# Step tables and the first projection of a two-layer graph network brought into one block

### What does this kernel compute?

```python
edge_index = jnp.stack([src, dst])
h = jnp.maximum(_layernorm(x, axis=-1), 0.0)
x = x + _L0_gnn_ref(h, edge_index, edge_attr_64, ...)   # GATv2, 4 heads of 32, then a graph norm
h = jnp.maximum(_layernorm(x, axis=-1), 0.0)
x = x + _L1_gnn_ref(h, edge_index, ...)                 # GAT, 8 heads of 16

# in _L0_gnn_ref
xl = (x @ Wl + bl).reshape(n, HEADS, C)
xr = (x @ Wr + br).reshape(n, HEADS, C)
ee = (eattr @ We).reshape(-1, HEADS, C)
msg = xl[src_a] + xr[dst_a] + ee
score = jnp.einsum('ehc,hc->eh', jax.nn.leaky_relu(msg, NEG_SLOPE), att)
# softmax over the edges of each destination, weighted sum of xl[src_a], graph norm, relu
```

### What does the change do?

One function, `prepare`, takes the place of `step_tables` and of the first layer's `load_weights` and `project`; the second layer keeps its own. All engines work in one block, on both jobs in turns.

- The nodes also come transposed from the host (`xT`). A matmul with (identity - 1/128) takes the mean away, ACT clips the result into `hT` and squares it, a one-column matmul sums the squares. One over the standard deviation is applied behind the projection, to its product: by DVE, with the bias added, for the table's half, and by ACT for the other.
- The bias of the right weights (`br`) is no longer added to `xr`. It is row 64 of the edge weights `we`, against a constant row of ones in `attrT` (and in the merge's `meanT`).
- The neighbour's key is read by an address shifted by one in the tile `keyx`; only each step's first and last key travel through memory. The key itself is destination + 1, or zero outside of the window. Resets are not sent through memory and back.
- Each chunk of 128 steps is gathered as soon as it is counted, and is waited for alone.
- There are three banks for the product instead of two.
- Semaphores are cleared by SyncE at the start of the edge stage and given to later stages.

```diff
         @block.gpsimd
         def _(pool):
...
-            pool.wait_ge(vec, FOUND)
             for c in range(KC):
+                pool.wait_ge(vec, COUNTED[c] + 1)
                 pool.indirect_dma_start(dstr[:, c, :], None, io.dst_rows,
-                                        bass.IndirectOffsetOnAxis(group_i[:, c:c + 1], 0)).then_inc(rows_dst, 16)
+                                        bass.IndirectOffsetOnAxis(group_i[:, c:c + 1], 0)).then_inc(rows_dst[c], 16)
+            for a, b in STORES:
+                pool.wait_ge(staged, b)
+                pool.dma_start(lay.table[a * P:b * P, :].rearrange("(w p) d -> p w d", p=P), stage[:, a:b, :]).then_inc(stored, 16)
+            pool.wait_ge(stored, 16 * len(STORES))
...
             sp.dma_start(lasts_i[:, :], bc(io.dst_lasts, P, GROUPS)).then_inc(loaded, 16)
...
+                sp.dma_start(att[:, :], bc(io.att, P, D)).then_inc(weights_in, 16)
+                sp.dma_start(both[:, 0:H, 0:C], by_head(io.wl)).then_inc(weights_in, 16)
+                sp.dma_start(both[:, H:2 * H, 0:C], by_head(io.wr)).then_inc(weights_in, 16)
+                sp.dma_start(bl[0:1, :, 0:C], by_head(io.bl)).then_inc(weights_in, 16)
+                sp.dma_start(t.we[0:DE, :, 0:C], by_head(io.we)).then_inc(weights_in, 16)
+                sp.wait_ge(zeroed, 1)
+                sp.dma_start(t.we[DE:DE + 1, :, 0:C], by_head(io.br)).then_inc(weights_in, 16)
+                sp.dma_start(t.src_k[:, :], io.src_cols).then_inc(tabs_in, 16)
 
                 sp.wait_ge(vec, FOUND)
                 sp.dma_start(io.tab_i[0, :].rearrange("(c p) -> p c", p=P), group_i[:, :]).then_inc(tabs_out, 16)
                 sp.dma_start(io.tab_i[1, :].rearrange("(c p) -> p c", p=P), win_i[:, :]).then_inc(tabs_out, 16)
                 sp.dma_start(io.tab_n[0, :].rearrange("(c p) -> p c", p=P), need[:, :]).then_inc(tabs_out, 16)
...
-                sp.wait_ge(vec, KEYED)
-                sp.dma_start(steps_of(io.keys, 1), key[:, :, :]).then_inc(keys_out, 16)
-                sp.dma_start(io.keys[0:1].rearrange("(a b) -> a b", a=1), tail[0:1, 0:1]).then_inc(keys_out, 16)
-                sp.wait_ge(keys_out, 32)
-                sp.dma_start(prev[:, :, :], steps_of(io.keys)).then_inc(keys_in, 16)
+                sp.dma_start(io.key_lasts[0:1].rearrange("(a b) -> a b", a=1), tail[0:1, 0:1]).then_inc(ends_out, 16)
+                sp.dma_start(io.key_firsts[KP:KP + 1].rearrange("(a b) -> a b", a=1), tail[0:1, 1:2]).then_inc(ends_out, 16)
+                sp.wait_ge(tabs_out, 48)
+                for row, table in ((t.groups, io.tab_i[0:1, :]), (t.wins, io.tab_i[1:2, :]), (t.need, io.tab_n[0:1, :])):
...
+                sp.wait_ge(vec, KEYED[-1])
+                sp.dma_start(column(io.key_lasts, 1), keyx[:, :, GE]).then_inc(ends_out, 16)
+                sp.dma_start(column(io.key_firsts, 0), keyx[:, :, 1]).then_inc(ends_out, 16)
...
+                sp.wait_ge(ends_out, 64)
+                sp.dma_start(keyx[:, :, 0], column(io.key_lasts, 0)).then_inc(ends_in, 16)
+                sp.dma_start(keyx[:, :, GE + 1], column(io.key_firsts, 1)).then_inc(ends_in, 16)
...
                 sp.wait_ge(vec, RESET)
-                sp.dma_start(steps_of(io.resets), reset[:, :, :]).then_inc(resets_out, 16)
-                sp.dma_start(io.resets[KP * GE:KP * GE + P].rearrange("(a b) -> a b", a=1), tail[0:1, :]).then_inc(resets_out, 16)
-                sp.wait_ge(resets_out, 32)
-                sp.dma_start(after[:, :, :], steps_of(io.resets, 1)).then_inc(resets_in, 16)
-
-                sp.wait_ge(resets_in, 16)
                 rows = io.resets_r.rearrange("(c p j) e -> p c j e", p=P, j=GS)
-                for c in range(KC):
-                    sp.dma_start(rows[:, c, :, 0:P], reset[:, c, :].rearrange("p (j e) -> p j e", e=P)).then_inc(rows_out, 16)
-                    sp.dma_start(rows[:, c, :, P:P + 1], after[:, c, :].rearrange("p (j e) -> p j e", e=P)[:, :, P - 1:P]).then_inc(rows_out, 16)
+                for j in range(GS):
+                    sp.dma_start(rows[:, :, j, :], rx[:, :, j * P:j * P + P + 1]).then_inc(rows_out, 16)
                 sp.wait_ge(vec, SUMMED)
...
+            def keep_bias():
+                dve.wait_ge(spread, 2)
+                dve.tensor_copy(bias[:, :], out[2][:, 0:RW]).then_inc(spread, 1)
+                dve.wait_ge(spread, 3)
+
+            def spreads(g):
+                w = windows_of(g)
+                dve.wait_ge(var_made, w.stop)
+                dve.tensor_scalar(var[:, w], var_ps[:, w], 1.0 / D, EPS, ALU.mult, ALU.add).then_inc(var_kept, 1)
+                dve.wait_ge(rooted, g + 1)
+                dve.reciprocal(std[:, w], std[:, w]).then_inc(inverted, 1)
+                dve.wait_ge(inverted, g + 1)
+
+            def stage_rows(q):
+                for w in quad(q):
+                    dve.wait_ge(made, w + 1)
+                    dve.scalar_tensor_tensor(stage[:, w, :], out[w % 3][:, 0:RW], std[:, w:w + 1], bias[:, :],
+                                             ALU.mult, ALU.add).then_inc(staged, 1)
+
+            def make_keys(c):
+
+                dve.wait_ge(rows_dst[c], 16)
+                step(dve.tensor_scalar(rel[:, c, :], dstr[:, c, :], shift[:, c:c + 1], None, ALU.subtract), False)
+                step(dve.tensor_scalar(node[:, c, :], dstr[:, c, :], 1.0, None, ALU.add))
+                step(dve.scalar_tensor_tensor(inside[:, c, :], rel[:, c, :], float(P - 1), rel[:, c, :], ALU.subtract, ALU.mult))
+                step(dve.scalar_tensor_tensor(keyx[:, c, 1:GE + 1], inside[:, c, :], 0.0, node[:, c, :], ALU.is_le, ALU.mult), False)
+                assert n[0] == KEYED[c]
+
+            def compare():
+                dve.wait_ge(vec, KEYED[-1])
+                step(dve.tensor_tensor(rx[:, :, 1:GE], keyx[:, :, 2:GE + 1], keyx[:, :, 1:GE], ALU.not_equal))
+                step(dve.tensor_scalar(rx[:, :, 1:GE], rx[:, :, 1:GE], -BIG, None, ALU.mult), False)
+
+            def compare_ends():
+                dve.wait_ge(ends_in, 32)
+                step(dve.tensor_tensor(rx[:, :, 0:GE + 1:GE], keyx[:, :, 1:GE + 2:GE], keyx[:, :, 0:GE + 1:GE], ALU.not_equal))
+                step(dve.tensor_scalar(rx[:, :, 0:GE + 1:GE], rx[:, :, 0:GE + 1:GE], -BIG, None, ALU.mult))
+                assert n[0] == RESET
+
+            def sum_resets():
+                for i in range(2):
+                    step(dve.tensor_reduce(sums[:, i, :, :], rx[:, :, i:GE + i].rearrange("p c (j e) -> p c j e", e=P), AX, ALU.add), False)
...
+            count_steps()
+            make_weights()
+            keep_bias()
+            spreads(0)
+            stage_rows(0)
+            stage_rows(1)
             for c in range(KC):
-                step(dve.tensor_scalar(before[:, :], ends_at[:, :], step_no[:, c:c + 1], 0.0, ALU.is_lt, ALU.add,
...
+                make_keys(c)
+            compare()
+            stage_rows(2)
+            stage_rows(3)
+            spreads(1)
+            compare_ends()
+            sum_resets()
+            for q in range(4, 8):
+                stage_rows(q)
+            spreads(2)
+            for q in range(8, QUADS):
+                stage_rows(q)
...
+            def square(q):
+                act.wait_ge(centred, q + 1)
+                wide = (quad(q).stop - quad(q).start) * P
+                act.activation(hT[:, columns(q)], xc[q % 2][:, 0:wide], ACT.Relu)
+                if q >= 2:
+                    act.wait_ge(var_made, quad(q - 2).stop)
+                act.activation(sq[q % 2][:, 0:wide], xc[q % 2][:, 0:wide], ACT.Square).then_inc(squared, 1)
+
+            def root(g):
+                act.wait_ge(var_kept, g + 1)
+                act.activation(std[:, windows_of(g)], var[:, windows_of(g)], ACT.Sqrt).then_inc(rooted, 1)
+
+            def keep_rows(q):
+                act.wait_ge(inverted, group_of(q) + 1)
+                for w in quad(q):
+                    act.wait_ge(staged, w + 1)
+                    act.activation(lay.dst_table[:, w * RW:(w + 1) * RW], out[w % 3][:, RW:2 * RW], ACT.Copy,
+                                   scale=std[:, w:w + 1]).then_inc(kept, 1)
+
...
+            for i, (a, b) in enumerate(PARTS):
+                act.dma_start(xT[:, a * P:b * P], io.xT[:, a * P:b * P]).then_inc(x_in[i], 16)
+            for q in range(QUADS):
+                square(q)
+                if q >= AHEAD:
+                    keep_rows(q - AHEAD)
+                if q in ROOTS:
+                    root(ROOTS[q])
+            for i in range(KC):
+                keep_turned(i)
+            root(2)
+            for q in range(QUADS - AHEAD, QUADS):
+                keep_rows(q)
+            for i in range(KC, 2 * KC):
+                keep_turned(i)
 
...
+            def centre(q):
+                for i, (a, b) in enumerate(PARTS):
+                    if a == quad(q).start:
+                        pe.wait_ge(x_in[i], 16)
+                if q >= 2:
+                    pe.wait_ge(squared, q - 1)
```

(211 more changed lines are left out.)

63 lines of the change are left out of this document (22 added, 41 removed).

### Where does the old version spend its time?

How to read it: one execution, slowest core, us unless ns; L and a number is a source line. 1 busy time by engine, 2 the same in 40 slices (tenths; PEclk the granted TensorE clock), 3 DMA queues, 4 the chain that set the end, 5 groups by cost and what they waited for, 6 DMA issues and landing times. The chain is left out here.

```text
span 4736.9 us, 106814 instructions
## 1 busy us (share of the span) xinstructions
PE 3380.3 (71%) x22363; PEld 2906.7 (61%) x22364; DVE 3329.3 (70%) x10061; ACT 2878.0 (61%) x8314; POOL 3191.1 (67%) x3427
## 2 busy tenths in 40 slices
PE   0498998889888998899743666666665666666661
PEld 0287888778777887888622555555554555555551
DVE  2588888888888888888775555555555555555657
ACT  0187777777777777777412766666666666666660
POOL 0177777777777777777301777777777777777771
PEclk9799999999999999999865678777778777777875
DMA  4244444444444444444213222222222222222223
GB/s 63 72 115 110 112 110 109 111 109 110 110 110 109 111 110 109 110 110 110 61 49 88 60 59 59 59 59 59 58 60 59 60 59 59 59 59 59 59 59 88
DMA packets 455422, 391.14 MB, mean 83 GB/s; under 512 B 307634, under 2 KB 397590, under 8 KB 455226
## 3 DMA queue, kind: packets, MB, share of 16 engines
q0 software_dynamic: 108096, 239.02, 22.8%
q1 hardware_dynamic: 347130, 150.41, 12.6%
HBM read 373.02 MB, written 16.11 MB: 82 GB/s over the span
## 5 line engine op out<-in xcount | busy, mean ns | idle before, releaser
L705 POOL DMA_INDIRECT gatv_rows<-table,gatv_idx x1614 | 1579.3, 978 | 484.2 <-issue 446.8
L705 POOL DMA_INDIRECT gat_rows<-table,gat_idx x1614 | 1536.0, 952 | 483.4 <-issue 446.9
L887 PE MATMUL gatv_msg<-we,gatv_attrT 128*128 128x132 f32 x3540 | 744.3, 292 | 109.5 <-ACT gatv_hotT L805 69.6
L929 PE MATMUL gatv_agg<-gatv_val,gatv_hot 128*128 128x201 f32 x3540 | 708.2, 336 | 11.5 <-DVE acc L1136 10.2
L929 PE MATMUL gat_agg<-gat_val,gat_hot 128*128 128x144 f32 x3540 | 705.8, 350 | 1.2 <-DVE acc L1136 1.2
L889 PE MATMUL gatv_msg<-xr,gatv_hotT 128*128 x3540 | 690.8, 277 | 0.0
L887 PEld LDWEIGHTS gatv_msg<-we,gatv_attrT 128*128 128x128 f32 x3540 | 535.9, 190 | 194.4 <-ACT gatv_hotT L805 87.9
L929 PEld LDWEIGHTS gat_agg<-gat_val,gat_hot 128*128 128x128 f32 x3540 | 638.0, 249 | 5.3 <-issue 2.1
L805 ACT ACTIVATE gat_hotT<-gat_hotT_ps 128x384 bf16<-128x384 f32 x590 | 283.6, 481 | 572.5 <-PE gat_hotT_ps L864 571.5
L787 ACT ACTIVATE gat_hot<-iota,gat_place 128x128 f32<-128x128 f32 x1770 | 577.6, 390 | 69.9 <-PE gat_agg L929 59.2
L810 ACT ACTIVATE gatv_mes<-gatv_mes 128x384 f32<-128x384 f32 x590 | 308.2, 522 | 493.9 <-DVE gatv_mes L997 466.8
(11 more groups left out here) (289 smaller groups left out, 5823.9 us busy)
## 6 DMA issues: line engine op xcount, KB each, us to landing
gatv_attrT<-in_attrT SPq DMA_DIRECT2D x590, 96.0 KB
gatv_val<-in_attr SPq DMA_DIRECT2D x590, 96.0 KB
gatv_rows<-table,gatv_idx POOLq DMA_INDIRECT x1614
gat_rows<-table,gat_idx POOLq DMA_INDIRECT x1614
gat_res<-resets_r SPq DMA_DIRECT2D x118, 60.5 KB
gatv_res<-resets_r SPq DMA_DIRECT2D x118, 30.2 KB
table<-gatp_stage SPq DMA_DIRECT2D x7, 476.0 KB, 3.1
gatm_own<-table POOLq DMA_DIRECT2D x7, 476.0 KB, 4.3
```

The source lines that it names most:

```text
L705: pool.indirect_dma_start(rows[:, at:at + RW], None, lay.table, bass.IndirectOffsetOnAxis(idx[slot // HALF][:, slot % HALF * GS + j:slot % ...
L887: pe.matmul(out, attrT[q][:, j * P:(j + 1) * P], t.we[:, :, :].rearrange("k h r -> k (h r)"), start=True, stop=False)
L929: ins = pe.matmul(agg[q % 2][:, 0:VW], hot[c.slot][:, s, :], val[c.slot][:, s, :], start=j == 0, stop=j == GS - 1)
```

### How fast was the old version?

| what | before |
|---|---|
| median of 3 runs | 4735.04 us (4731.56 to 4737.31) |
| the profiled execution: its time, its span | 4738.53 us, 4736.9 us |
| busy share of the span: PE, DVE, ACT, POOL | 71%, 70%, 61%, 67% |
| granted TensorE clock over the span | 0.857 |
| moved by DMA | 391.14 MB, 83 GB/s |

### Faster or slower?

Run time went down by 2.4%.

The changed kernel takes 4618.22 us (median of 4 runs, 4615.24 to 4619.89), the kernel before beside it 4733.3 us: a ratio of 0.9758, 95% interval 0.9742 to 0.9773, or 115 us less.

What follows compares the result with a forecast made beforehand. The stage ahead of the first edge loop was taken as a series of waits, no engine full. Edge stage near 105 us instead of 216.65, 111 us less, about 2 us given back: 4735 - 109 = 4626 us, range 4604 to 4650.

Steps and rivals of the forecast that it cites:

- The gather still sets the pace: Ahead of the edge loop: destination-row gather, issued some 4 us earlier but beside 3.2 MB of nodes, landed near 48 us.
- Keys and compare about 5 us: In the step tables, after the gather lands: making the keys and comparing them cost about 5 us.
- Ends compared and sums near 70 us: At the end of the step tables: done near 70 us, since only 640 keys at either end travel.
- 16 windows staged by then, 35 us from there: In the projection: 16 of 49 windows staged near 70 us, the rest done for an edge stage start near 105 us.
- 33 windows at 0.6 us, 20 us: In the projection: the other 33 windows at about 0.6 us (matmul 584 ns, three banks, shared copies) take 20 us.
- transposes of 5 us each, partly behind them: Ahead of the edge stage: transposes of rel and last, about 5 us each, partly behind the 33 windows.
- the last store and the block's end 4 us: Just ahead of the edge stage: the last store and the end of the block take 4 us.
- Ones rows and cleared semaphores give back 2 us: Cost of the change: the ones rows and the cleared semaphores give back about 2 us of the gain.
- The other side, a lower clock of the loop: First edge loop: granted clock 0.99 to about 0.92 stretches PE work some 130 us, about 4755 us; chance of slower 0.02.

### Why was the prediction right?

The main cause of the measured 115 us: the work ahead of the first edge loop ends at 104.01 us instead of 216.65 us, 112.64 us earlier, and the loops behind it run as before (2110 us of the first loop hold 1897 us of PE work against 1893, at a granted clock of 0.99 both times). No engine was full in that stage before; it was a chain of waits, and it was shortened in three places of similar size. With the new tables alone, the work behind the tables began at 67.87 us instead of 104.83 us, 37 us earlier. The new projection took 68.7 us behind the old tables and 73.7 us behind the new ones, instead of 111.8 us: 43 or 38 us. And running the two in one block instead of one behind the other brought the edge stage from 139.16 to 104.01 us, 35 us.

- **The total, 4626 us in a range of 4604 to 4650 us.** Measured 4618.22 us. The start of the edge stage was forecast near 105 us and came at 104.01 us; that close a hit is in part luck, as errors of 5 to 10 us in the steps below cancelled. Most of the 8 us between forecast and time lie elsewhere: the remainder was forecast 2 us longer and was 7.3 us shorter in the profiled execution, 2.4 us by the medians, and the forecast started from a median 1.7 us above the one measured beside the change. Between the kernel before and one with the same code from the edge stage on the remainder moved by 5.8 us too.
- **"The gather still sets the pace", landed near 48 us.** This step failed. Its last chunk landed at 37.8 us at the latest (issued at 17.12 us, the longest landing 20.7 us), and DVE began the keys at 37.59 us without a wait, having staged eight windows first. The order of DVE's own program set that time, and with it the projection's first products: DVE had stood waiting for them, 4.26 us before the bias and 4.09 us before the first window. In the kernel before, the gather was slow because of three small writes (640 elements of 4, 4 and 2 bytes) issued beside it, from 14.76 us on, with the five gathers from 15.03 us on: with those writes alone moved behind it, its chunks landed in 3.0 to 3.3 us instead of 18.5 to 27.4 us. The nodes were not what made the last chunk late: it took 20.7 us with their traffic beside it and 20.4 us without it, in the kernel that has tables and projection in two blocks. The chunks ahead of it did take longer beside the nodes, 7.6 us at the least against 2.8 us there.
- **Keys and compare about 5 us.** Mis-sized: 9.0 us for the keys of five chunks (37.59 to 46.63 us) and 3.5 us for the compare. Each chunk takes four instructions of 0.35 to 0.56 us. A start 10 us earlier than forecast and this sum, 7.5 us longer, cancelled, which is why the next milestone was met.
- **Ends compared and sums near 70 us, "since only 640 keys at either end travel".** The time was met, the reason is not what the runs show: their write took 9.7 us (46.63 to 56.30 us, 10.1 us with the new tables alone), where the whole key tile had taken 4.72 us before. The trip was hidden, as DVE staged eight windows meanwhile.
- **16 windows staged by then, 35 us from there.** The sum is right: the last table instruction of DVE ended at 67.4 us, the seventeenth window was staged next, and the edge stage began 36.6 us later. The forecast did not name the price of sharing DVE: PE stood still for 10.68 and 5.39 us with every bank full.
- **33 windows at 0.6 us, 20 us; transposes of 5 us each, partly behind them; the last store and the block's end 4 us.** The windows were mis-sized. The 584 ns were taken for a window, but a window's product is two such instructions: 95 were recorded for 49 windows, 40.1 us busy, 0.8 us a window. In the changed kernel the first 16 of the 33 windows took 17.2 us (67.42 to 84.64 us), 1.08 us each with their centring and square sums; the last 17 took 9.1 us (89.14 to 98.20 us), 0.53 us each, as only the product was left to do. That is 26 us, not 20. Between them 4.5 us of transposes lay open, and from 98.20 us to the edge stage it took 5.8 us. The terms of the forecast, 34 us at most without any overlap, had been rounded up to 35. The clock is in these numbers: a product of four windows took 2.38 us from 34.90 us on and 3.87 us from 55.33 us on, after PE had stood still.
- **Ones rows and cleared semaphores give back 2 us.** Right in size, for the ones rows: from the start of the edge stage to its first matmul it takes 16.49 us instead of 14.35 us, with 2.01 us of fills on DVE in between. The clearing of the semaphores shows only in SyncE's first load, which comes 1.6 us after the start of the stage instead of with it.
- **The other side, a lower clock of the loop.** It did not come about: 0.99 in both. (1893 us of PE work at 0.92 instead of 0.99 would be 144 us longer, not 130.)

The forecast had no split of the gain into its parts. A guess made before the experiments, that doing both at once would be the largest part, was wrong: with the same tables and the same projection in two blocks the edge stage began at 139.16 us, so two thirds of the gain need no overlap at all.

### What carries over to other kernels?

A stage in which no engine is full is shortened by making each chain of waits shorter as well as by laying two of them side by side; here the first gave 77 us and the second 35 us. When two jobs share an engine with a fixed order, look for the engine that starves while the other job has it: here PE stood still for 16 us in all, once its three product banks were full. A transfer that seems slow should be looked at together with what was issued just ahead of it, and moving the small writes elsewhere pays only if nothing on the path stands behind them there (24.1 us won at the gather, 13.7 us left at the end). And moving less did not make a transfer shorter where it was cut into single elements: 5 KB of key ends took twice as long to write as the 960 KB of all keys; what helped was to do other work meanwhile.

### What did the runs show of the hardware?

**Three small writes held up the transfers issued behind them.** The write of 640 two-byte elements landed 27.7 us after its issue in the kernel before, and the chunks of the 0.98 MB gather beside it took up to 27.4 us. This is the kernel before, from 20 to 40 us (PE, weight loads, DVE, ACT, POOL, clock, DMA share, GB/s): the DMA engines are 94% busy and move 31 GB/s.

```profile
20.00:40.00 20.00, 0.00 (x0) 0.00 (x0) 0.00 (x0) 0.00 (x0) 0.94 (x1) 1.00 0.94 31
```

With the writes moved behind the gather, the two-byte write took 24.8 us all the same, with no large transfer beside it for its first 13 us; the four-byte writes landed after 8.0 and 9.3 us. The last two lines are that kernel's stretches before the key write and under it: the DMA engines idle first, then are busy all the time for 35 GB/s.

```profile
tab_n<-need SPq DMA_DIRECT2D x1, 1.2 KB, 24.8
```

```profile
32.00:38.00 6.00, 0.00 (x0) 0.00 (x0) 5.90 (x4) 0.00 (x0) 0.00 (x0) 1.00 0.00 0
...
44.00:50.00 6.00, 0.00 (x0) 0.00 (x0) 0.00 (x0) 0.23 (x1) 0.00 (x0) 1.00 1.00 35
```

This points to the two-byte write, but no run moves it alone, and none shows the mechanism. The Trainium skill, "DMA: Bandwidth & Descriptors", Specifications, gives 512 B as the smallest transfer at line rate, with a read-modify-write below it; the slow landings agree with a penalty on small writes, while no run here shows the read-modify-write itself.

**The clock fell after the holes that the shared DVE left.** PE alone in the kernel after (busy, granted clock, DMA share, GB/s):

```profile
34.00:38.00 4.00, 3.89 (x20) 1.00 0.00 0
38.00:50.00 12.00, 2.37 (x15) 0.73 0.06 1
50.00:56.00 6.00, 4.95 (x14) 0.50 0.01 3
...
60.00:64.00 4.00, 3.00 (x16) 0.94 0.56 162
64.00:67.00 3.00, 0.00 (x0) 1.00 0.97 279
67.00:72.00 5.00, 3.61 (x9) 0.53 1.05 121
72.00:77.00 5.00, 5.00 (x13) 0.50 0.02 2
77.00:84.00 7.00, 6.77 (x36) 0.96 0.01 2
```

Twice PE stood still and then ran at 0.50, the level of 1.2 GHz, before it was granted 2.4 GHz again. Four windows with their centring and their variances took 7 us at the lower level (52.06 to 58.99 us) and 3.9 us at the higher (33.23 to 37.12 us). A shared DVE is not the only way to such a fall: with the new projection alone, in its own block, the clock on record was 0.50 from 118 to 126 us, with no longer wait of PE than 1.06 us just before. The Trainium skill, "TensorE: Matmul & The Clock Gate", Part 1, has the slower clock as the idle state and full speed as what activity brings; the falls after the holes agree, while the first 8.5 us of the kernel, with PE idle, are recorded at 1.00.

**The granted clock is not the whole of it.** These are timeline lines of the kernel after:

```profile
26.16 2.08 PE L459 MATMUL xc<-xT,cent 128*128 128x512 f32 x2 [0.46 <-DVE bias L343]
...
33.23 1.02 PE L459 MATMUL xc<-xT,cent 128*128 128x512 f32 x2
```

The same centring matmul took twice as long at 26 us as at 33 us, though the windows from 26 to 28 us and from 33 to 35 us both give a granted clock of 1.00. At a recorded clock of 0.50, at 52.06 us, it took 1.91 us, so the length at 26 us is that of the lower level, which the record does not show. This is no matter of a kernel's first microseconds alone: in the kernel with the same tables and projection in two blocks the same matmul took 2.05 us at 84.27 us and 1.02 us at 101.18 us, with 1.00 on record for both, and with the new projection alone it took 1.10 us at 112.58 us already. Those are the 5 us between the two lengths of the same projection, 73.7 and 68.7 us, as far as the traces tell. Why the record misses it is left open here; the length of a known matmul is the safer reading.
